# Six of thirty-two normalisation tiles on GpSimd, input loads in another sequence, and every engine's program in a new order

**Profile.** The page is one execution under the profiler, slowest core; times in us unless marked ns, Lnnn a source line. Parts: engine busy times, 40 slices in busy tenths (PEclk is TensorE's granted clock), DMA queues, the critical chain, the costliest instruction groups (busy, mean ns, idle before and its releaser), DMA issues.

```text
span 129.9 us, 2429 instructions
## 1 busy us (share of the span) xinstructions
PE 123.4 (95%) x809; PEld 103.4 (80%) x809; DVE 119.5 (92%) x274; ACT 104.8 (81%) x278; POOL 114.1 (88%) x124
## 2 busy tenths in 40 slices
PE   2969999999999999999999999999999999999992
PEld 2959986657667668999668988997887789999992
DVE  2789999999999999999999999999999999999831
ACT  0589999999999998998978797769996886838350
POOL 4448899999999999999999999999998999999400
DMA  4894000000000000000200011010002000202022
GB/s 109 243 372 169 5 5 0 0 3 0 0 0 0 5 0 0 0 0 0 82 6 3 0 39 47 0 56 25 0 0 86 0 0 0 81 5 81 0 101 61
DMA packets 4363, 5.14 MB, mean 40 GB/s; under 512 B 576, under 2 KB 2432, under 8 KB 4352
## 3 DMA queue, kind: packets, MB, share of 16 engines
q1 hardware_dynamic: 3264, 4.44, 10.0%
q10 hardware_dynamic: 1088, 0.56, 1.4%
HBM read 2.90 MB, written 2.10 MB: 38 GB/s over the span
## 4 chain that ended last, share of the span: by engine, by line
PE 73%; ACT 13%; DVE 6%; DMA 4%; SPq 1%; issue 1%; ACTq 0%
PE ps L1889 17%; PE ps L1872 8%; PE ps L1876 8%; PE ps L1869 8%; PE ps L1840 7%; PE ps L1881 5%; DMA x_all<-x 4%; PE ps L1854 3%; PE ps L1821 3%; ACT silu L684 3%; PE ps L1859 3%; PE ps L1860 3%; PE ps L1849 3%; PE ps L1835 2%; DVE h L1324 1%; PE ps L1865 1%
## 5 line engine op out<-in xcount | busy, mean ns | idle before, releaser
L1889 PE MATMUL ps<-w_t,hq_t 128*128 128x128 f32 x192 | 25.2, 276 | 0.0
L1889 PEld LDWEIGHTS ps<-w_t,hq_t 128*128 128x128 f32 x192 | 23.5, 192 | 1.1 <-issue 0.2
L393 POOL TENSOR_TENSOR yh<-h,h_r 128x704 f32<-128x704 f32 (+1 forms) x20 | 22.8, 1146 | 0.5 <-ACT h_r L688 0.5
L1872 PE MATMUL ps<-w_t,xq_t 128*128 128x352 f32 x64 | 22.7, 465 | 0.0
L1869 PE MATMUL ps<-w_t,xq_t 128*128 128x352 f32 x64 | 22.2, 461 | 0.0
L398 POOL TENSOR_TENSOR hq<-qh,h_max 128x704 f32<-128x704 bf16 (+1 forms) x16 | 19.7, 1235 | 0.0
L384 POOL TENSOR_TENSOR kv<-kv 128x288 f32<-128x288 f32 x24 | 19.2, 798 | 0.4
L694 ACT ACTIVATE hq_t<-ps 128x384 f32<-128x384 f32 x32 | 14.7, 486 | 3.4 <-PE ps L1876 3.3
L378 POOL TENSOR_TENSOR kv<-v_sb,kv 128x1024 f32<-128x1024 f32 x8 | 15.8, 1972 | 0.6 <-ACT kv L659 0.3
L388 POOL TENSOR_TENSOR o_codes<-kv,q_n 128x1024 f32<-128x1024 f32 (+1 forms) x9 | 15.9, 1774 | 0.0
L1293 DVE TENSOR_REDUCE h_max<-h 128x44 f32<-128x748 f32 (+1 forms) x20 | 14.9, 754 | 0.0
(11 more groups left out here) (124 smaller groups left out, 296.9 us busy)
## 6 DMA issues: line engine op xcount, KB each, us to landing
x_all<-x SPq DMA_DIRECT2D x8, 256.0 KB, 5.5
out<-out_sb SPq DMA_DIRECT2D x7, 256.0 KB, 2.0
out<-out_sb SPq DMA_DIRECT2D x4, 64.0 KB, 1.6
w_raw<-w_down ACTq DMA_DIRECT2D x1, 176.0 KB, 5.3
w_raw<-w_up ACTq DMA_DIRECT2D x1, 128.0 KB, 3.2
w_raw<-w_gate SPq DMA_DIRECT2D x1, 128.0 KB, 3.3
wqk_raw<-w_qkv ACTq DMA_DIRECT2D x1, 128.0 KB, 5.3
wqkv_t<-w_qkv ACTq DMA_DIRECT2D x1, 64.0 KB, 5.0
```

Of the source, the lines that this page charges most:

```text
L393: return nc.gpsimd.tensor_tensor(blocks(yh[:, p, lo * FF:hi * FF], n), h[:, p, lo * HB:hi * HB, 0:BLOCK], spread(h_r[:, p, lo * HB:hi * HB ...
L1872: return nc.tensor.matmul(ps[:, bank, 0:FF], xq_t[:, b % 2, j * P:(j + 1) * P], w_t[:, FFP:FFP + FF], start=True, stop=True)
L1889: last = nc.tensor.matmul(ps[:, bank, j * P:(j + 1) * P], hq_t[:, b % 2, j, c * P:(c + 1) * P], w_t[:, 2 * FFP + c * P:2 * FFP + (c + 1) * P],
```

**Starting point.**

| what | value |
|---|---|
| median of three runs | 131.58 us |
| the profiled execution, its own time | 131.75 us |
| its span, first to last instruction | 129.9 us |
| PE busy | 123.4 us, 95% |
| DVE busy | 119.5 us, 92% |
| POOL busy | 114.1 us, 88% |
| ACT busy | 104.8 us, 81% |
| read from and written to memory | 2.90 and 2.10 MB |

**Computes.**

```python
xn  = (x - mean) / sqrt(var + 1e-5)
# branch 1: causal linear attention, 16 heads of 8, two codes per head
q, k, v = split(xn @ w_qkv.T)
q = softmax((q @ code) * s) * s
k_exp = exp(k @ code * s - max over time)
kv = cumsum(k_exp * v) / (cumsum(k_exp) + 1e-9)
a  = (q . kv) @ w_out.T
# branch 2: gated network, each operand of each product rounded to a 4-bit grid per 16 numbers
g = fp4(xn) @ fp4(w_gate).T ; u = fp4(xn) @ fp4(w_up).T
f = fp4(silu(g) * u) @ fp4(w_down).T
out = x + a + f
```

**Modification.**

- Six of the 32 tiles of xn are made by POOL, with a tensor_scalar of 128x128 (multiply by rstd, add shift): tiles 2 and 3 of batch 0, and all four of batch 1. ACT makes the other 26. They count on a semaphore of their own, `xnp_done`.
- POOL does `constants` before `pads`, and `heads_mask` before `root`. It scales up before gate; gate, not up, is dequantised and transposed first.
- The loads of w_down and of the v part of w_qkv go from ACT's queue to SP's: v behind x[1], w_down behind x[2].
- PE has 13 calls of `unread` in place of 17, five of them ahead of its first real work in place of seven.
- All other steps are the same in kind, shape and number on each engine, and stand in another order, with other PSUM banks and other waits. At the end, batch 7's tiles are finished in the order 3, 1, 0, 2 in place of 1, 0, 3, 2, with one tile of `down` and not two behind the wait for the last eviction.

Of the diff (2,749 lines, nearly all of it order) the parts that the text speaks of:

```diff
@@ SP @@
             sp.dma_start(x_all[:, 1, :], x_v[1]).then_inc(x_in[1], 16)
+            sp.dma_start(wqkv_t[:, HEADS + HC:], w_qkv[2 * D:3 * D, :]).then_inc(wv_in, 16)
             sp.wait_ge(x_in[0], 16)
             sp.dma_start(x_all[:, 2, :], x_v[2]).then_inc(x_in[2], 16)
+            sp.dma_start(w_raw[:, 2 * FFP:], w_down).then_inc(down_in, 16)
             sp.dma_start(wo_t[:, :], w_out_t).then_inc(wo_in, 16)
...
@@ POOL @@
+            def normalise(b, j):
+                c = slice(j * D, (j + 1) * D)
+                return nc.gpsimd.tensor_scalar(out=xn[:, b % 2, c], in0=x_all[:, b, c], scalar1=rstd[:, b, j:j + 1], scalar2=shift[:, b, j:j + 1], op0=ALU.mult, op1=ALU.add)
+
+            constants().then_inc(setup_done, 1)
             pads()
-            constants().then_inc(setup_done, 1)
             pool.wait_ge(setup_done, 1)
+            heads_mask()
             pool.wait_ge(veps_done, 1)
             root(0, 1).then_inc(rpow_done, 1)
             pool.wait_ge(nmean_done, 1)
             pool.wait_ge(rpow_done, 1)
             shift_of(0, 1).then_inc(shift_done, 1)
-            heads_mask()
+            pool.wait_ge(shift_done, 1)
+            normalise(0, 2).then_inc(xnp_done, 1)
+            normalise(0, 3).then_inc(xnp_done, 1)
             pool.wait_ge(code_in, 16)
             code_differences().then_inc(cdiff_done, 1)
+            pool.wait_ge(up_r_done, 1)
+            w_scale('up')
             pool.wait_ge(gate_r_done, 1)
-            w_scale('gate')
-            pool.wait_ge(up_r_done, 1)
-            w_scale('up').then_inc(up_y_done, 1)
+            w_scale('gate').then_inc(gate_y_done, 1)
...
             shift_of(1, 2).then_inc(shift_done, 1)
+            pool.wait_ge(shift_done, 2)
+            normalise(1, 3).then_inc(xnp_done, 1)
+            normalise(1, 1).then_inc(xnp_done, 1)
+            normalise(1, 0).then_inc(xnp_done, 1)
+            normalise(1, 2).then_inc(xnp_done, 1)
...
-            pool.wait_ge(vsb_done, 1)
+            pool.wait_ge(kexp_done, 1)
             k_times_v(0).then_inc(kvm_done, 1)
...
@@ ACT @@
-            act.dma_start(w_raw[:, 2 * FFP:], w_down).then_inc(down_in, 16)
-            act.dma_start(wqkv_t[:, HEADS + HC:], w_qkv[2 * D:3 * D, :]).then_inc(wv_in, 16)
...
             act.wait_ge(shift_done, 1)
             normalise(0, 1).then_inc(xn_done, 1)
             normalise(0, 0).then_inc(xn_done, 1)
-            normalise(0, 3).then_inc(xn_done, 1)
-            normalise(0, 2).then_inc(xn_done, 1)
...
-            act.wait_ge(shift_done, 2)
-            normalise(1).then_inc(xn_done, 1)
...
@@ PE @@
             unread()
-            unread()
-            unread()
-            pe.wait_ge(xn_done, 4)
+            pe.wait_ge(xnp_done, 2)
+            pe.wait_ge(xn_done, 2)
             transpose_xn(0, 0).then_inc(xnT_done, 1)
...
+            pe.wait_ge(qx_done, 2)
+            qkv(1, 3).then_inc(qkv_done, 1)
+            pe.wait_ge(xn_done, 3)
+            transpose_xn(2, 6).then_inc(xnT_done, 1)
...
+            gate(0, 3, 1).then_inc(gate_done, 1)
...
+            gate(0, 2, 6).then_inc(gate_done, 1)
             unread()
             unread()
...
+            prefix(0, 2).then_inc(base_done, 1)
...
+            transpose_xn(3, 5).then_inc(xnT_done, 1)
...
+            down(7, 0, 1, False).then_inc(down_done, 1)
+            project_tile(7, 2, 7, True).then_inc(wo_done, 1)
             pe.wait_ge(hqt_done, 32)
-            down(7, 3, 3, False).then_inc(down_done, 1)
-            down(7, 2, 1, False).then_inc(down_done, 1)
+            down(7, 2, 7, False).then_inc(down_done, 1)
```

More of the change, by code:

```diff
@@ L638, in guess_square, with normalise @@
                 return nc.scalar.activation(guess_sq[:, lo:hi, :], guess[:, lo:hi, :], ACT.Square)
-            def normalise(b, tile=None):
+            def normalise(b, tile=None, some=range(TILES)):
                 p = b % 2
-                for j in (range(TILES) if tile is None else (tile,)):
+                for j in (some if tile is None else (tile,)):
                     last = nc.scalar.activation(xn[:, p, j * D:(j + 1) * D], x_all[:, b, j * D:(j + 1) * D], ACT.Identity,
@@ new lines, in _ @@
+            gate(1, 0, 6).then_inc(gate_done, 1)
+            pe.wait_ge(h_done, 4)
+            gate(1, 3, 0).then_inc(gate_done, 1)
+            pe.wait_ge(kmax_done, 3)
+            transpose_k_max(2, 2).then_inc(kmaxT_done, 1)
+            pe.wait_ge(silu_done, 6)
+            pe.wait_ge(ocod_done, 1)
+            transpose_o(0, 0, 4, 6).then_inc(oT_done, 1)
+            pe.wait_ge(kneg_done, 3)
+            k_shift(2, 2).then_inc(kshift_done, 1)
+            pe.wait_ge(add3_done, 2)
+            prefix(1, 7).then_inc(base_done, 1)
@@ new lines, in _ @@
+            gate(2, 3, 3).then_inc(gate_done, 1)
+            pe.wait_ge(qh_done, 1)
+            gate(3, 1, 6).then_inc(gate_done, 1)
+            pe.wait_ge(silu_done, 9)
+            transpose_xn(4, 0).then_inc(xnT_done, 1)
+            pe.wait_ge(silu_done, 10)
+            gate(3, 0, 1).then_inc(gate_done, 1)
+            pe.wait_ge(silu_done, 11)
+            gate(3, 3, 2).then_inc(gate_done, 1)
+            pe.wait_ge(silu_done, 12)
+            gate(3, 2, 3).then_inc(gate_done, 1)
+            pe.wait_ge(h2_done, 3)
@@ new lines, in _ @@
+            pe.wait_ge(resid_done, 1)
+            transpose_xq(4, 0, 4, 7).then_inc(xqT_done, 1)
+            pe.wait_ge(add3_done, 4)
+            pe.wait_ge(qsum_done, 4)
+            prefix(3, 0).then_inc(base_done, 1)
+            pe.wait_ge(kneg_done, 5)
+            k_shift(4, 1).then_inc(kshift_done, 1)
+            pe.wait_ge(xqt_done, 6)
+            transpose_hq(1, 1, 7).then_inc(hqT_done, 1)
+            pe.wait_ge(h2_done, 6)
+            gate(4, 2, 5).then_inc(gate_done, 1)
+            transpose_xn(6, 6).then_inc(xnT_done, 1)
@@ new lines, in _ @@
+            pe.wait_ge(silu_done, 18)
+            gate(5, 2, 1).then_inc(gate_done, 1)
+            pe.wait_ge(silu_done, 19)
+            pe.wait_ge(hq_done, 6)
+            transpose_hq(1, 2, 5).then_inc(hqT_done, 1)
+            pe.wait_ge(h2_done, 7)
+            up(4, 0, 3 + 0).then_inc(up_done, 1)
+            up(4, 1, 3 + 1).then_inc(up_done, 1)
+            pe.wait_ge(silu_done, 20)
+            gate(5, 3, 1).then_inc(gate_done, 1)
+            pe.wait_ge(qn_done, 4)
+            down(1, 1, 0, True).then_inc(down_done, 1)
@@ new lines, in _ @@
+            pe.wait_ge(silu_done, 21)
+            transpose_hq(1, 3, 7).then_inc(hqT_done, 1)
+            pe.wait_ge(h2_done, 8)
+            up(5, 3, 3 + 1).then_inc(up_done, 1)
+            up(5, 2, 3 + 0).then_inc(up_done, 1)
+            down(1, 2, 0, False).then_inc(down_done, 1)
+            project(1, 0, False).then_inc(wo_done, 1)
+            pe.wait_ge(qh2_done, 3)
+            qkv(5, 5).then_inc(qkv_done, 1)
+            pe.wait_ge(hqt_done, 8)
+            down(1, 3, 0, False).then_inc(down_done, 1)
@@ new lines, in _ @@
+            down(1, 0, 0, False).then_inc(down_done, 1)
+            pe.wait_ge(h2_done, 9)
+            transpose_xn(7, 3).then_inc(xnT_done, 1)
+            pe.wait_ge(qrel_done, 6)
+            transpose_k_max(5, 5).then_inc(kmaxT_done, 1)
+            pe.wait_ge(hq_done, 7)
+            transpose_hq(2, 1, 4).then_inc(hqT_done, 1)
+            prefix(4, 7).then_inc(base_done, 1)
+            pe.wait_ge(kneg_done, 6)
+            k_shift(5, 5).then_inc(kshift_done, 1)
+            transpose_o(2, 0, 4, 0).then_inc(oT_done, 1)
@@ new lines, in _ @@
+            pe.wait_ge(hqt_done, 10)
+            down(2, 3, 2, True).then_inc(down_done, 1)
+            down(2, 1, 2, False).then_inc(down_done, 1)
+            pe.wait_ge(h2_done, 10)
+            qkv(6, 3).then_inc(qkv_done, 1)
+            pe.wait_ge(hqt_done, 11)
+            down(2, 0, 2, False).then_inc(down_done, 1)
+            pe.wait_ge(hqt_done, 12)
+            down(2, 2, 2, False).then_inc(down_done, 1)
+            project(2, 2, False).then_inc(wo_done, 1)
+            pe.wait_ge(hq_done, 9)
```

2076 lines of the change are left out of this document (995 added, 1081 removed).

**Effect.** New time over old: 0.989, so faster.

Four runs of the changed kernel gave 132.46, 129.63, 131.08 and 129.90 us, median **130.49**, beside 131.63 of the kernel before on the same chip: a ratio of 0.989, 95% interval 0.986 to 0.993. The forecast of 130.5 is met, but the four runs lie 2.8 us apart at four different values, where three of the four of the kernel before lie within 0.3 us (the fourth took 132.50), so the first thing to explain is the scatter. The profiled execution is the slowest of the four, 132.46 us with a span of 130.7; read alone it would make the change look like a loss.

What follows compares the result with a forecast made beforehand. No single engine bounds by share: TensorE's early start and work done by about 22 us set the end, then whether VectorE keeps up. VectorE's 0.3 plus tail 1.35 less 0.5 gives 1.1 us less, 130.5; range 129.3 to 132.0.

Steps and rivals of the forecast that it cites:

- three terms of the sum: Whole kernel: VectorE's lead of 0.3 us plus the tail's 1.35, less 0.5 of new waits, 1.1 us less.
- the walk of the first 10 us: Start: `shift` at 6.14, GpSimd's two tiles to 6.95, `transpose_xn(0)` at 7.1 (0.8 us earlier), `qkv(0)` near 9.2.
- Four unread calls fewer: TensorE: the calls only filled holes, so removing them is worth 0; 1.8 us if they had stood in the way.
- the late clock: Rival, start: TensorE idle 6.1 to 7.1 us, then records of 0.22 until about 10 or beyond; 132.2 us, chance 0.09.
- The tiles on GpSimd: Start: six tiles at 0.41 us each, 2.4 us leaving ACT for GpSimd, 1.8 of it replacing a wait.
- rival D: Rival, start: GpSimd's tiles cost 1.0 us each, deciding from 0.58 a tile against a lead of 1.0; 132.6, chance 0.12.
- 10 to 20 us: GpSimd: second batch's shift at 10.5, four tiles to 12.2, `k_times_v(0)` at 14.4; VectorE's `add_prefix(0)` at 20.3.
- TensorE's lead: TensorE: 1.6 us of real work ahead at 22.1 us, 1.9 on the walk to 37 us.
- Behind 20 us: VectorE: about 1.1 us of small waits between 40 and 120 us, not counted as gained; 0.5 charged for new waits.
- rival C: Rival, whole kernel: lead kept in full and VectorE's small waits go too, 1.9 to 2.3 us gained; 129.5, chance 0.10.
- The tail: From VectorE's last dequantisation to its last sum: 3.45 us could shrink to 2.1, up to 1.35 gained.
- B: Rival: TensorE's lead is eaten by 1.1 to 1.9 us of new waits, about nothing gained; 131.4, chance 0.19.

Runs made afterwards that it cites:

- e2: Changed kernel with seven unread calls ahead of the first real work, not five; median 130.12 us over six runs, ratio 0.9895.
- e1: Changed kernel run again unaltered, twelve runs; median 131.29 us; ratio 0.991 from the seven below 132. Slow executions with granted clock 1.000 were read as late rises.
- e8: Changed kernel with seven unread calls ahead, started a microsecond earlier from a buffer of their own; 129.96 us, ratio 0.9872.
- e10: e8 without the eight later unread calls; median 131.05 us over ten runs, ratio 0.995.
- e9: e8 with each of GpSimd's six tiles made twice, first into a spare buffer; 132.53 us, 2.57 more than e8.
- e5: e2 with the six tiles of xn back on ACT; 131.65 us, ratio 1.002.
- e6: e2 with the old sequence of loads (w_down and v weights from ACT's queue); 130.27 us, ratio 0.989.
- e7: Kernel before with only the six tiles of xn moved to GpSimd; 132.41 us, ratio 1.006.

**Why the prediction was right, and where not.**

The median and the sign came out as forecast, the way there did not: of the three terms of the sum two have the wrong sign and the third is a third of its size, and of the four calls that were put at nothing, the two ahead of the first real work decide whether a run takes 129.9 us or up to 3 more. The price of a tile on GpSimd and the walk of the first 10 us were nearly right. The terms stand against e2, since there the clock is undisturbed; its span is 128.7 where the walk had 128.8.

**Four unread calls fewer, put at 0: the step that failed.** The prediction itself wrote that 17 slow and 3 fast records end at 6.1 us, "just behind that point" where the clock rises, and gave the late clock 0.09. In 16 runs of the changed kernel 9 were disturbed: the clock came late in 4 by the sign given at e1, and fell again in 5 (once in 3, for longer in 2). The price was undersized too: 132.2 was forecast, 132.5 to 132.6 came with a late clock (against 129.9 for the undisturbed runs, 2.6 to 2.7 us). The argument against it was that today's gap of 0.51 us did no harm. The gap alone does not decide: `qkv(0)` stays fast after 0.56 (e8) and 1.10 us (e10), and runs at the low level after 0.94 (e1) and 1.38 (e9). What does decide a fall was not found. Of the four calls, the two ahead are the ones that count: e2 has them back and not the two later ones, and all of its six runs lie at or below 130.47. The rise itself comes at no fixed place: in e8 and e10 the same 28 records start at 1.04 and take 6.00 and 5.35 us. The Trainium skill (TensorE: Matmul & The Clock Gate, Part 1) says that the gate watches activity at a free-running phase, so that the number of slow matmuls varies from run to run of one kernel. These runs agree: one kernel, three times. The prediction had cited that rule and not drawn its consequence, that 20 records ending at the edge make a coin toss.

**The tiles on GpSimd.** 0.447 us each, 0.43 in sequence, against 0.41 taken: right, and rival D's dear tile falls. The Trainium skill (GPSIMD Engine Reference, "When to use GPSIMD", Engine selection) calls one-input operations there roughly line-rate; read by the 0.29 of the earlier trace rows, as the prediction read it, that would be a tile of 0.29, and the trace doesn't agree: 0.447, somewhat above the 0.41 that the prediction worked out for a two-input product of this size. D's point of decision, 0.58 us a tile, was wrong: if the one-for-one of e9 holds for smaller steps too, each tenth of a microsecond a tile costs 0.6 us, an estimate. What the move frees was misread: ACT is 99% busy from 10 to 20 us, but only 48% in the first 10, where two of the six tiles stood:

```profile
0.00:10.00 10.00, 6.49 (x39) 6.09 (x40) 6.33 (x26) 4.80 (x16) 4.68 (x19) 1.00 0.79 246
```

**The first 10 us.** `shift` at 6.08 (6.14), the first pair to 7.26 (6.95), transposes at 7.36 (7.1) in the result's profile, where the calls don't hold them back, `qkv(0)` at 9.54 in e8 (9.2). A wait of GpSimd for its own last result costs 0.1 us each time (in e2 11.15 + 0.20 = 11.35, next start 11.46), which the walk left out.

**10 to 20 us: the shortfall.** Predicted were the second batch's shift at 10.5, its tiles to 12.2 and `k_times_v(0)` at 14.4; measured 11.15, 13.2 and 15.04, and 14.73 in e8. `add_prefix(0)` came at 21.43 and 21.13, not 20.3. From `k_times_v(0)` to `add_prefix(0)` are 6.35 us in the earlier trace rows and 6.39 in e2, so the start loses on GpSimd ahead of it, and e9 shows that time added there is paid in full. GpSimd's time up to `k_times_v(0)` can be added up. Before, three waits stood there, of 1.82 (ahead of L358), 0.27 and 0.31 us, 2.40 in all; in e2 one is left, a new one of 0.51 us for ACT's `x_r`, which the walk did not have. ACT makes it at 9.25, behind `keep_xn` at 8.65, which waits for the transposes that the seven calls hold back to 8.02. So 1.89 of waiting is gone, and 0.43 of `heads_mask`; the six tiles add 2.56 and the `x_dequant` that now stands ahead 0.58. That makes 0.82 us later, and 15.04 - 14.23 = 0.81 was measured. The walk had tiles and `x_dequant` in it; what it left out are the 0.51 and the 0.1 of each dependent step. In e8 the transposes start at 7.60, the wait of 0.51 is gone, and `k_times_v(0)` comes at 14.73.

TensorE's lead came out smaller than the 1.6 us of the walk: by its first `up` matmul it has done the two gate tiles and the transposes of xn(3) more, as predicted, but starts it at 22.90 and not 22.09, so 0.8 is left. The silu table loads at 23.85, 0.7 later than before and not at the same time.

**Behind 20 us: the gain, put at a loss.** The prediction saw 1.1 us of small waits on VectorE, counted none of them as gained and charged 0.5 for new ones. VectorE from the start of `add_prefix(0)` to the end of its last dequantisation, before and in e2:

```profile
20.58:124.35 103.77, 103.27 (x672) 85.14 (x671) 101.88 (x215) 88.31 (x221) 99.86 (x90) 1.00 0.05 17
```

```profile
21.43:123.64 102.21, 101.90 (x671) 85.40 (x669) 101.34 (x214) 87.57 (x217) 99.28 (x89) 1.00 0.05 19
```

It takes 1.56 us less; idle time fell from 1.89 to 0.87 us, and the other 0.5 is less busy time, of which 0.14 only moved ahead of the mark (16.91 us busy there, not 16.77). The waits of VectorE that the view lists between these two marks before are five, 1.27 us in all:

```profile
DVE out_sb L1316 <- PE ps L1881: 0.3, 1, 0.3
DVE k_max L1219 <- PE ps L1840: 0.3, 1, 0.3
DVE den_p L1249 <- ACT ps L668: 0.3, 1, 0.3
DVE h L1324 <- PE ps L1872: 0.2, 1, 0.2
DVE sh L1329 <- ACT ps L706: 0.2, 1, 0.2
```

In e2 it lists none between the marks. The one it has near them is that of `add_prefix(0)` itself, which ends where the stretch begins and so counts to the start:

```profile
DVE kv L1243 <- PE ps L1864: 0.4, 1, 0.4
```

Behind the mark no new waits came, and the old ones went. So the steady part gained 1.56 where the sum had -0.5, by the very mechanism that the prediction gave rival C. That the new order and not the tiles or the loads does this is by elimination (e5, e6, e7 leave the distance as it is); which of the moved steps does it was not tried, so the cause of this gain stays open beyond that.

**The tail, put at 1.35, gave 0.45.** From the end of the last dequantisation to the end of the last sum: 127.81 - 124.35 = 3.46 before, 128.67 - 125.67 = 3.00 after, in each profile of the new order. The sign set for it, less than 2.5 us, was missed. The walk counted the least path for one tile, but three sums still stand behind TensorE, one after the other, with waits of 0.61, 0.93 and 0.61 us for `project_tile` and `down`, 2.15 in all where the kernel before has 2.60.

**The sum** for an undisturbed clock: start -0.85, steady part +1.56, tail +0.45, in all 1.16 less, against 1.1 predicted (+0.3, -0.5, +1.35). The three terms were off by -1.15, +2.06 and -0.90, which cancel. The median of the result, 130.49, is moreover the middle between two runs near 129.8 and two above 131; over the 16 runs it is 131.16, and 6 of the 16 lie above the range's end of 132.0. That it met 130.5 to a hundredth is chance.

**C**, the lead kept in full at 129.5, comes nearest to the seven undisturbed runs (129.63 to 130.05); **B**'s new waits did not occur behind the start, though TensorE's lead was half eaten by 22 us.

**What to carry to other kernels.**

In this kernel the matmuls issued to warm TensorE's clock had to end close to where the real work starts, and well behind the point where the clock rises; if either is cut fine, time an unaltered kernel a dozen times and look for separate values before believing a median. Move work to an engine only with a list of what else is moved ahead of its next important step: a wait that covers the work is spent once. To compare two orders of one pipeline, take the distance between two marks on the bounding engine; here one mark split a net gain of 1.2 us into a start that loses 0.85 and a rest that gains 2.0.

**What the hardware showed that was not expected.**

- One program, three times: about 129.9, 131.2 and 132.6 us with five unread calls ahead. One execution at each of the two upper values was traced: at 131.23 the clock falls again (e1), at 132.46 it rises late (the result).
- The granted clock reads 1.00 while records run at the low level before the first rise (matmuls of 421 to 584 ns to 14.9 us in the changed kernel), yet it shows the later falls as 0.50 (e1, e9, e10).
- The clock can rise and soon fall back: fast transposes at 7.41, after 0.94 us of idling, and then `qkv(0)` at the low level (e1; the 0.88 of the stretch from 8 to 10 us puts the fall near 9.5). After 1.10 us of idling it stayed up until 12.0, and then, TensorE having been busy for 0.85 of 2 us, was low until about 19 us (e10).
- GpSimd's tensor_scalar with two scalars for each partition takes 0.447 us for 128x128, and a doubling of six of them moved the end by 2.57 us, one for one (e9).
